# A token, attention and expert kernel on eight cores: input in quarters from padded rows, scores over 128 rows, second norm's weights on the tokens, a new order

**Profiler page.** One profiled execution on the slowest core, in us unless ns is written; L12 is line 12 of the kernel. 1 busy time (PEld: TensorE's weight loads), 2 busy tenths in 40 slices (PEclk: granted clock), 3 DMA queues, 4 the chain that ended last, 5 costly groups with the idle time before them and its releaser, 6 DMA issues.

```text
span 107.8 us, 1931 instructions; the slowest of 8 cores (102.2 to 107.8 us)
## 1 busy us (share of the span) xinstructions
PE 99.2 (92%) x671; PEld 80.3 (74%) x671; DVE 55.6 (52%) x247; ACT 42.3 (39%) x105; POOL 33.7 (31%) x67
## 2 busy tenths in 40 slices
PE   5897999669999999999999999999997999999990
PEld 2185565348788889999999775775675899999980
DVE  0002005499549054866446769150557865599652
ACT  4000011467364133717232353560995374433210
POOL 7600000005333038116322606400383390600840
PEclk9999999985555555555555555556999755589999
DMA  2999999933000000000000000000000000000000
GB/s 30 239 287 303 298 283 204 203 111 128 0 0 9 0 0 0 0 9 18 0 0 9 3 0 0 18 9 0 0 6 3 0 0 0 0 6 0 0 0 27
DMA packets 2073, 5.95 MB, mean 55 GB/s; under 512 B 1088, under 2 KB 1184, under 8 KB 1680
## 3 DMA queue, kind: packets, MB, share of 16 engines
q1 hardware_dynamic: 2064, 5.84, 20.1%
HBM read 5.61 MB, written 0.07 MB: 53 GB/s over the span
## 4 chain that ended last, share of the span: by engine, by line
PE 69%; DMA 13%; DVE 8%; SPq 2%; issue 2%; ACT 2%; POOLq 1%; POOL 1%; DVEq 0%
DMA small<-in_w_small 13%; PE bank L1077 10%; PE bank L845 7%; PE bank L1010 6%; PE bank L1047 5%; PE bank L1120 5%; PE bank L1030 4%; PE bank L970 3%; PE bank L948 3%; PE bank L925 3%; PE bank L914 3%; PE bank L927 3%; DVE XN L627 2%; PE bank L934 2%; PE bank L957 2%; PE bank L877 2%
## 5 line engine op out<-in xcount | busy, mean ns | idle before, releaser
L1077 PE MATMUL bank<-FT,WH 128*114 128x288 f32 (+5 forms) x30 | 11.7, 399 | 0.0
L845 PE MATMUL bank<-zeros 128*128 128x128 bf16 x94 | 10.6, 287 | 0.8 <-DVE G L560 0.8
L1077 PE MATMUL bank<-FT,WL 128*114 128x288 f32 (+5 forms) x30 | 10.9, 376 | 0.0
L718 DVE TENSOR_REDUCE MXC<-bank 128x1 f32<-128x512 f32 (+3 forms) x15 | 7.6, 551 | 4.1 <-PE bank L1010 3.1
L529 ACT ACTIVATE PR<-bank,bias 128x384 f32<-128x384 f32 (+2 forms) x18 | 8.3, 528 | 3.6 <-PE bank L1032 2.8
L550 ACT ACTIVATE SI<-bank,bias 114x288 f32<-114x288 f32 (+1 forms) x12 | 6.0, 502 | 8.8 <-PE bank L1077 8.8
L845 PEld LDWEIGHTS bank<-zeros 128*128 128x128 bf16 x94 | 8.3, 133 | 1.5 <-DVE G L560 0.9
L877 PE MATMUL bank<-X,G 128*64 128x256 f32 x64 | 9.1, 446 | 0.0
L361 POOL TENSOR_TENSOR H<-H,BB 128x192 f32<-128x192 f32 x3 | 1.9, 618 | 20.9 <-DVE BB L607 20.9
L1077 PEld LDWEIGHTS bank<-FT,WH 128*114 128x114 f32 (+1 forms) x30 | 8.2, 273 | 0.0
L1077 PEld LDWEIGHTS bank<-FT,WL 128*114 128x114 f32 (+1 forms) x30 | 8.1, 271 | 0.0
(11 more groups left out here) (176 smaller groups left out, 209.6 us busy)
## 6 DMA issues: line engine op xcount, KB each, us to landing
X<-in_x SPq DMA_DIRECT2D x2, 1088.0 KB, 9.3
WR<-in_w_exp SPq DMA_DIRECT2D x2, 682.2 KB, 17.4
W<-in_w SPq DMA_DIRECT2D x1, 684.0 KB
cst<-in_consts SPq DMA_DIRECT2D x1, 452.0 KB, 11.8
small<-in_w_small SPq DMA_DIRECT2D x1, 403.0 KB, 14.3
Wt<-in_w_tok SPq DMA_DIRECT2D x1, 315.0 KB
HO<-H SPq DMA_DIRECT2D x3, 24.0 KB, 1.9
...
```

The lines of the kernel that those rows point to most:

```text
L718: ve.tensor_reduce(MXC[:, t, i:i + 1], bank[banks["max", t, i][0]][:, 0:w], AX.X, ALU.max, negate=True).then_inc(z["s_max"], 1)
L845: pe.matmul(unread[:, 0:P], zeros[:, 0:P], zeros[:, 0:P], start=True, stop=True)
L1077: ins = pe.matmul(bank[i][0:m, first:end], w[:, base + c0:base + c0 + m], FT[:, first:end], start=start, stop=not start)
```

**Timings so far.**

| | us |
|---|---|
| median of 3 runs | 109.51 |
| lowest and highest | 108.14, 110.36 |
| profiled execution, its own time | 109.65 |
| span of its slowest core (core 5) | 107.8 |
| spans of the 8 cores | 102.2, 102.3, 106.9, 106.4, 104.2, 107.8, 106.6, 102.6 |

**Task.**

```python
def reference(x, txt, ...):              # x (2, 64, 128, 64), txt (2, 128, 64)
    # tokens: patches of 16 steps, stride 8, edge padded; rfft of each patch, real and
    # imaginary parts flattened, times W.T: (2, 1024, 64); txt appended: L = 1152
    h = concat([tok(x, W), txt], axis=1)
    n = layernorm(h)
    q, k, v = split(n @ W_qkv + b_qkv)
    q, k = q - mean(q), k - mean(k)
    k2 = l2norm_over_tokens(k*k / (sum(k*k) + 1e-7))
    q2 = l2norm_over_channels(q*q / (sum(q*q) + 1e-7))
    h = h + (v + q2 @ (k2.T @ v) / sqrt(L)) @ W_out + b_out
    z = layernorm(h)
    # causal attention, 4 query heads, 2 key heads of 16, rotary, rmsnorm weight ln1_w
    a = z + attention(rmsnorm(z) * ln1_w) @ wo.T
    f = rmsnorm(a) * ln2_w
    w = top2(softmax(f @ router_w.T))     # 8 experts, hidden 170, two per token
    return h + a + sum_e w[e] * ((silu(f @ w1[e].T) * (f @ w3[e].T)) @ w2[e].T)
```

**Modification.**

- X comes in four transfers, not two, each followed by its own tap matmuls, copy, transposition and placing. The transfers' order is new (small ahead of X), and Wt, dft_sb and W2 are padded to 128 rows. small shrinks from 128 rows of 806 columns to 80 rows of 321; what it held of the feed-forward part and of Wo, and the centring matrix out of cst, come by transfers of their own. The identity is made on GpSimd and not loaded.
- KT and QT have 128 rows, of which 96 and 97 are the rows in use beyond the 96 slots, and QT's other ones are zero. The matmuls for the row maximum take all 128 rows (96 before), those for the exponential too (98 before).
- ln2_w is no longer multiplied into WR by VectorE. It is the scale of the copy of the normalised tokens (FT), whose low half is made by VectorE after the transposition; the high and low parts of the weights are made from WR as it was loaded, the low part by VectorE and not by GpSimd.
- ORDER is new: 74 dummy matmuls in 6 places (94 in 12 before), 10 warm-up matmuls (8 before).

```diff
-XCH = 2
+XCH = 4
...
-WARM = 8
+WARM = 10
 PVLAG = 2
 SLOTS = 3 * KVW
-KROWS = SLOTS + 2
+KROWS = P
 
...
+         "w_out": ["w_x2"], "w_ft": ["w_fL"], "w_route": ["w_top"], "early": ["silu", "gate"], "hidden": ["silu", "gate"]}
...
+    a_kr.0 prep_qk.0 tap.0 tap.1 tok_copy.0 tap.2 tok_turn.0 tok_copy.1 tok_turn.1 a_stats.0 tok_copy.2 tok_turn.2 tap.3 wvo.0 a_stats.1 tok_place.0
+    tok_place.1 tok_turn.3 a_turn.0 a_norm.0 a_turn.1 a_kr.1 tok_place.2 a_qk.0 a_norm.1 a_stats.2 wvo_copy.0 a_rstd.0 cen.0 a_turn.2 a_bias.0 tok_copy.3
+    prep_ln1.0 a_rstd.1 a_qk.1 a_kr.2 a_norm.2 tok_place.3 a_xT.0 bb.0 a_r.0 a_rstd.2 a_square.0 a_n2.0 a_r.1 a_kv.0 a_xT.1 a_n2.1 a_q2.0 a_bias.1
+    prep_id.0 bb_copy.0 a_fourth.0 a_square.1 keep.0.14 a_fourth.1 prep_ffn.0 a_qk.2 a_kv.1 keep.1.17 a_kv.2 a_turnq.0 kv_out.0 a_turnq.1 b_mix.0 a_rq.0
+    a_xT.2 a_r.2 b_mix.1 a_n2.2 a_turnq.2 kv_sum.0 kv_end.0 a_q2.1 a_square.2 b_h1.0 a_fourth.2 prep_mask.0 a_bias.2 keep.2.3 b_turn.0 a_rq.1 b_mix.2
+    b_projk.0 b_hl.0 b_h1.1 a_rq.2 b_rq.0 a_q2.2 kv_rsqrt.0 b_stats.0 a_end.0 b_projq.0 a_end.1 b_turn.1 high.0 keep.3.11 b_hl.1 b_stats.1 a_end.2 b_hqT.0
...
+    weigh.0.2 row_max.7.0 max.8.1 score.1.0 score.1.1 score.1.2 row_max.7.1 exp.1.0 score.1.3 row_max.8.0 score.1.4 score.1.5 w_exp.1 max.8.2 row_max.8.1
+    w_out.0 weigh.1.0 exp.1.1 weigh.1.1 exp.1.2 exp.1.3 weigh.1.2 exp.1.4 row_turn.2 row_max.8.2 w_exp.2 row_split.2 exp.1.5 weigh.1.3 w_x2.0 weigh.1.4
+    weigh.1.5 row_put.2 w_rs.0 score.2.0 score.2.1 exp.2.0 score.2.2 y_copy.1 exp.2.1 score.2.3 exp.2.2 score.2.4 low.0 low.1 score.2.5 exp.2.3 low.2
+    exp.2.4 score.2.6 exp.2.5 low.3 score.2.7 low.4 exp.2.6 score.2.8 w_out.1 low.5 weigh.2.0 weigh.2.1 weigh.2.2 low.6 w_norm.0 weigh.2.3 w_x2.1
+    weigh.2.4 exp.2.7 weigh.2.5 weigh.2.6 weigh.2.7 exp.2.8 weigh.2.8 add.0 w_ft.0 w_rs.1 y_copy.2 w_out.2 w_route.0 w_fT.0 add.1 w_ft.1 low.7 w_fT.1
+    keep.5.23 w_norm.1 w_fL.0 w_ft.2 w_x2.2 early.0 w_top.0 add.2 w_route.1 w_norm.2 early.1 hidden.0 w_fL.1 w_rs.2 hidden.1 early.2 w_fT.2 hidden.2
+    w_fL.2 w_top.1 silu.0 hidden.3 w_best.0 w_route.2 gate.0 gate.1 gate.2 silu.1 gate.3 w_top.2 combine.0 silu.2 w_best.1 combine.1 hidden.4 hidden.5
+    silu.3 hidden.6 silu.4 gate.4 hidden.7 combine.2 silu.5 gate.5 silu.6 gate.6 combine.3 combine.4 hidden.8 hidden.9 silu.7 silu.8 combine.5 combine.6
+    w_best.2 silu.9 combine.7 gate.7 weight.0 gate.8 combine.8 gate.9 silu.10 weight.1 weight.2 gate.10 hidden.10 combine.9 gate.11 hidden.11 weight.3
+    combine.10 weight2.0 silu.11 combine.11
 """
...
-        FL = sb("FL", [OG, NG, 2, C], F32R)
+        FL = sb("FL", [OG, NG, 2, C])
...
-            sp.dma_start(dft_sb[:, :, :], dft).then_inc(z["s_wtok"], 16)
+            sp.dma_start(dft_sb[:, :, :], dft).then_inc(z["s_dft"], 16)
             sp.dma_start(Wt[:, :, :], w_tok).then_inc(z["s_wtok"], 16)
-            sp.dma_start(X[:, 0], x[0]).then_inc(z["s_x0"], 16)
-            sp.dma_start(X[:, 1], x[1]).then_inc(z["s_x1"], 16)
+            sp.dma_start(small[:, :], w_small).then_inc(z["s_small"], 16)
+            for b, landed in enumerate(("s_x0", "s_x1", "s_x2", "s_x3")):
+                sp.dma_start(X[:, b], x[b]).then_inc(z[landed], 16)
+            sp.dma_start(H[:, TILES - 1, :], txt).then_inc(z["s_txt"], 16)
+            sp.dma_start(ffn[:, :], w_ffn).then_inc(z["s_ffn"], 16)
             sp.dma_start(cst[:, :], consts).then_inc(z["s_cst"], 16)
-            sp.dma_start(small[:, :], w_small).then_inc(z["s_small"], 16)
-            sp.dma_start(H[:, TILES - 1, :], txt).then_inc(z["s_txt"], 16)
             for h in range(2):
                 sp.dma_start(WR[C * h:C * h + C, :], w_exp).then_inc(z["s_exp"], 16)
             sp.dma_start(W2[:, :, :], w_2).then_inc(z["s_w2"], 16)
+            sp.dma_start(WoZ[:, :, :], w_o).then_inc(z["s_wo"], 16)
...
             po.memset(zeros[:, :], 0.0).then_inc(z["warm"], 1)
+            link(po.memset(ident[:, :], 1.0))
+            po.affine_select(ident[:, :], ident[:, :], [[-1, P]], ALU.is_equal, 0.0, base=0, channel_multiplier=1).then_inc(z["c_id"], 1)
...
             po.memset(KT[SLOTS:KROWS, :].bitcast(F32), 1.0).then_inc(z["c_rows"], 1)
             po.wait_ge(z["c_rows"], 2)
+            po.memset(QT[SLOTS:KROWS, :].bitcast(F32), 0.0).then_inc(z["c_rows"], 1)
+            po.wait_ge(z["c_rows"], 3)
...
-            def low(i):
-
-                part = lambda w: w[:, WCOLS // SPLITS * i:WCOLS // SPLITS * (i + 1)]
-                po.wait_ge(z["w_hi"], i + 1)
-                po.tensor_tensor(part(WL), part(WR), part(WH), ALU.subtract).then_inc(z["w_split"], 1)
...
-                ac.wait_ge(z["w_ln2"], i + 1)
+                if i == 0:
+                    ac.wait_ge(z["s_exp"], 32)
                 ac.activation(part(WH), part(WR), ACT.Copy).then_inc(z["w_hi"], 1)
...
             def tok_place(b):
                 ac.wait_ge(z["h_tp"], b + 1)
-                ac.activation(H[:, 4 * b:4 * b + 4, :].rearrange("p (h t) c -> p h t c", h=2),
-                              bank[banks["tok_turn", b][0]][:, 0:4 * C].rearrange("p (t h c) -> p h t c", t=2, h=2), ACT.Copy).then_inc(z["h_copied"], 1)
+                ac.activation(H[:, 2 * b:2 * b + 2, :], bank[banks["tok_turn", b][0]][:, 0:P].rearrange("p (h c) -> p h c", h=2), ACT.Copy).then_inc(z["h_copied"], 1)
...
                 ac.wait_ge(z["w_ft"], n + 1)
-                ac.activation(FT[:, OG * n:OG * n + OG], bank[banks["w_ft", n][0]][:, 0:OG], ACT.Copy).then_inc(z["w_fT"], 1)
+                ac.activation(FT[:, OG * n:OG * n + OG], bank[banks["w_ft", n][0]][:, 0:OG], ACT.Copy, scale=WR[:, WCOLS:WCOLS + 1]).then_inc(z["w_fT"], 1)
...
             ve.wait_ge(z["g_ready"], 1)
-            ve.tensor_copy(G[:, :, :], bank[0][:, :].rearrange("p (o i) -> p i o", i=TAPS)).then_inc(z["g_done"], 1)
+            for i in (0, RUN):
+                ve.tensor_copy(G[:, i:i + RUN, :], bank[0][:, :].rearrange("p (o i) -> p i o", i=TAPS)[:, i:i + RUN, :]).then_inc(z["g_done"], 1)
 
             def prep_id(_):
-                ve.wait_ge(z["s_cst"], 16)
-                ve.tensor_copy(identr[:, :], ident).then_inc(z["c_idr"], 1)
+                ve.wait_ge(z["c_id"], 1)
+                ve.tensor_copy(identb[:, :], ident[:, :])
+                ve.tensor_copy(identr[:, :], ident[:, :]).then_inc(z["c_idr"], 1)
...
-                part = WR[:, WCOLS // SPLITS * i:WCOLS // SPLITS * (i + 1)]
-                if i == 0:
-                    ve.wait_ge(z["s_exp"], 32)
-                ve.tensor_scalar(part, part, WR[:, WCOLS:WCOLS + 1], None, ALU.mult).then_inc(z["w_ln2"], 1)
+            def low(i):
+
+                part = lambda w: w[:, WCOLS // SPLITS * i:WCOLS // SPLITS * (i + 1)]
+                ve.wait_ge(z["w_hi"], i + 1)
+                ve.tensor_tensor(part(WL), part(WR), part(WH), ALU.subtract).then_inc(z["w_split"], 1)
 
             def prep_ln1(_):
...
             def w_norm(n):
                 ve.wait_ge(z["w_rs"], n + 1)
                 rs = st[0:OG, n, 43:44]
-                link(ve.tensor_scalar(FL[:, n, 0, :], X2[:, n, :], rs, None, ALU.mult))
-                ve.scalar_tensor_tensor(out=FL[:, n, 1, :], in0=X2[:, n, :], scalar=rs, in1=FL[:, n, 0, :], op0=ALU.mult, op1=ALU.subtract).then_inc(z["w_fl"], 1)
+                ve.tensor_scalar(FL[:, n], X2[:, n, :].unsqueeze(1).to_broadcast([OG, 2, C]), rs, None, ALU.mult).then_inc(z["w_fl"], 1)
+
+            def w_fL(n):
+
+                ve.wait_ge(z["w_fT"], n + 1)
+                if n == 0:
+                    ve.wait_ge(z["s_exp"], 32)
+                part = FT[C:P, OG * n:OG * n + OG]
+                ve.scalar_tensor_tensor(out=part, in0=bank[banks["w_ft", n][0]][C:P, 0:OG], scalar=WR[C:P, WCOLS:WCOLS + 1], in1=part,
+                                        op0=ALU.mult, op1=ALU.subtract).then_inc(z["w_fL"], 1)
...
             def cen(_):
 
...
-            def taps(b, dst, steps):
+            def tap(b):
+                if b == 0:
+                    pe.wait_ge(z["g_done"], 1)
+                pe.wait_ge((z["s_x0"], z["s_x1"], z["s_x2"], z["s_x3"])[b], 16)
+                dst = take(banks["tap", b][0], ("h_fm", b + 1))
                 half = VCH // 2
-                for i in steps:
+                for i in range(TAPS):
                     j, q = divmod(i, RUN)
+                    if b == 0 and i == RUN:
+                        pe.wait_ge(z["g_done"], 2)
                     for h in range(2):
                         ins = pe.matmul(dst[C * h:C * h + C, 0:half * NPATCH], G[:, i, :], X[:, b, q, half * h:half * h + half, j:j + NPATCH],
                                         start=(i == 0), stop=(i == TAPS - 1), tile_position=(0, C * h))
-                return ins
-
-            def tap(b):
-                if b == 0:
-                    pe.wait_ge(z["g_done"], 1)
-                pe.wait_ge((z["s_x0"], z["s_x1"])[b], 16)
-                taps(b, take(banks["tap", b][0], ("h_fm", b + 1)), range(TAPS // 2))
-
```

(109 more changed lines are left out.)

36 lines of the change are left out of this document (11 added, 25 removed).

**Forecast.** The prediction took TensorE to set the time nearly throughout, busy at a granted clock of 0.50 from about 24 to 74 us. Its sum was 109.5 - 3.5 - 1.5 - 1.5 = 103.0 us, range 97.5 to 107.5.

**Outcome.** Faster: a run takes 6.9% less time than it did.

| | before | after |
|---|---|---|
| median, us | 109.3 (4 runs, 108.14 to 110.36) | 101.93 (4 runs, 101.36 to 102.62) |
| ratio of the fast runs | | 0.9308, 95% interval 0.9168 to 0.9449 |
| profiled execution, us | 109.65 | 101.36 |
| span of the slowest core | 107.8 (core 5) | 99.6 (core 4) |
| TensorE busy on it | 99.2, 92% | 91.7, 92% |

The ratio leaves out slow runs, in which the cores of one die show a lower clock than the others. A fifth run of the kernel after, not in its median, took 102.79 us.

A forecast was written before the change was run, and what follows sets the result against it.

The forecast's parts named there:

- The front: Up to TensorE's saturated stretch: taps end about 1.5 us earlier, first group leaves the serial chain; 3.5 us off.
- The middle: Half-clock stretch ahead of the experts: dummy matmuls fall from 94 to 74, so fewer sit there; 1.5 us off.
- The clock: Scores: fuller matmuls over 128 rows may bring TensorE's higher clock back earlier; 1.5 us off, very unsure.
- The tail: One short VectorE pass of w_norm goes and one comes after the transpose; counted as nothing.
- The other side: Last stage: VectorE's subtractions and fewer dummies leave gaps, lower clock holds throughout; 112.0 us; slower given 0.04.

**Why the prediction was right.**

The kernel took 101.93 us where 103.0 was forecast. Front and scores came about as forecast. The middle had a wrong reason, and a gain in the experts came that was not in the sum. That the total is as near as 1.1 us is in part luck, as the misses go both ways: on the slowest cores the front gave 4.1 us for 3.5 forecast, the middle 0.9 for 1.5, the clock 3.7 for 1.5, and the tail cost 0.7 for 0.

**The front.** The prediction took 3.5 us off the point at which TensorE becomes busy without a gap, from taps (the matmuls that make the tokens from X) that end earlier and from a first group whose norm is done behind the taps. Measured: the taps end 2.0 us earlier on the slowest cores, the first transposition of normalised tokens starts 3.3 us earlier (21.50 to 18.16 us), the last ends 4.1 us earlier (26.2 to 22.1). Two runs look at the parts. With the statistics made to wait for all four quarters of X, so that nothing overlaps the taps, the first row-maximum matmul came 3.7 us later and the kernel took 103.81 us, 1.9 more. With the transfer of small sent late again and the first transposition waiting for cst, which held the identity before the change, the taps ended at 18.7 to 21.3 us instead of 16.6 to 17.6, and the kernel took 103.89, 2.0 more; part of that is a fall of the clock in the experts on its two slowest cores. The prediction laid the late end of the taps on two transpositions and a product that stand in between; those cost 0.8 us. On six of the eight cores of the kernel before it was the wait for small, 1.2 to 2.5 us. The slowest core's page hides it: its first 48 tap matmuls took 148 ns each (7.11 us), where the first 32 of the core with the longest wait took 115 (3.67 us), so small had landed when it came to it.

**The middle.** 1.5 us were forecast from fewer dummy matmuls in the stretch at half clock. This step was wrong: between 24 us and the first row-maximum matmul the slowest core has 52 dummies before and 51 after. Of the 20 that the change drops, 19 stood around the taps. From the last transposition of normalised tokens to the first row-maximum matmul the slowest core still needs 0.9 us less (28.7 to 27.8), the size of the product with the centring matrix, which took 1.0 us in this stretch before and now comes ahead of its end, at 20.6 us. No run moved that product alone.

**The clock.** 1.5 us were forecast from score matmuls over 128 rows instead of 96 and 98, and called very unsure. The mechanism is borne out, and the term was too small. In the scores, the higher clock comes back at 58 to 63 us and not at 68 to 75, and the stretch from the first row-maximum matmul to the last weighting is 1.5 us shorter on the slowest core. With 96 and 98 rows put back in the changed kernel the clock came back at 71 to 74 us and the time was 104.27, 2.3 more. With 128 rows alone put into the kernel before it came back at 64 to 72 us and the time was 107.38 where the kernel before took 109.29; the quickest runs of the two are equal, so there the trace carries the claim. In all six traces with 128 rows the clock was back 8.5 to 13.9 us after the first row-maximum matmul, in the two with fewer 13.4 to 23.2 us. The premise held that more rows cost nothing: with 512 columns at 0.50 one takes 750 ns over 128 rows and 739 over 96. In the experts, where nothing was forecast, three of the eight cores had fallen to 0.50 for 10 us before, and none does now; from the first product to the last combining matmul the slowest core needs 17.2 us and not 19.4. No run settles what stopped these falls: 23 dummies stand ahead of the experts in both kernels, and with 128 rows alone put into the kernel before no core fell either. With the 23 left out of the changed kernel all cores fell, the experts took 19.6 us at the median of the cores, and the kernel took 105.82 us, though 101.55 in its quickest run.

**The tail.** Forecast as nothing for the passes that come and go. From the last weighting with V to the first product the slowest core needs 4.4 us, 0.7 more than before. That the weights of the second norm moved to the tokens was not tried alone, so no run tells its share. The 8 subtractions for the low part of the weights take 0.5 us each on VectorE, 4.0 in all, where GpSimd took 7.2.

**The other side.** The forecast's way to a slower kernel was that the lower clock would hold through the experts. It did not. The run without the 23 dummies shows that the road was real: all eight cores fell ahead of the experts, and it took 3.9 us more at the median, not the 9 that were feared.

**The main cause** of the 7.4 us is thus TensorE, which is busy for 92% of the span in both kernels: it starts its unbroken work 3 to 4 us earlier, and it spends 41 us at 0.50 of its clock where it spent 50 (medians of the eight cores, in stretches of 1 us). Full rows in the score matmuls are what the runs show to bring the clock back early. Undone one at a time, the 128 rows give back 2.3 us, the overlap of the first norm 1.9, the early inputs 2.0; by the quickest runs it is 2.0, 1.2 and 1.3. Only the first lies clear of the spread of the kernel after, and the three need not add up, as each run moved the clock as well. A run with the old order behind the new front took 109.17 us, but 3.4 us of it is a wait for the tokens' low half that neither kernel has; what the new order is worth by itself stays open.

The Trainium skill, TensorE: Matmul & The Clock Gate, section "What's actually happening", has the two levels of 1.2 and 2.4 GHz and says that a busy TensorE is released to the higher one. The levels agree with the rows (0.50 and 1.00). The release does not: before the change TensorE was busy from 27 to 72 us but for 0.1 us, at 0.50, and the same matmuls over more rows were released sooner. Here the measurement decides.
